# Two transformer layers with cross attention and experts: all loops written out, the projections in the order keys, values, queries, and unread matmuls in attention's first and last group

## The diff under test

All `Fori` loops become Python loops, so that every round is written out with constants. In `project`, keys come first and each chunk waits only for the context columns that it reads; then the values, with the turning of the next batch's context between them and that of the tokens after the fourth pair of tiles; then the queries. The layer norm of the tokens is cut into three parts between other work. The loads of the context move from GpSimd's queue to SyncE's, ahead of a batch's stores; keys and values are stored before queries. In `attend`, `keep_busy` issues pairs of matmuls whose results nobody reads: three pairs after each of the first 30 maximum runs, one pair per key tile in the last group. The first group's maxima are turned into bank 2. Biases of the routed experts are loaded earlier, and the rows for them are scattered 4, 6, 6, 6, 6, 4, 0, 0 per step where it was 4 each.

```diff
-                            pe.wait_ge(t_done, b * NTB + TB + 1)
-                            n = 0
-                            for kind, half, chunks in COMBOS:
-                                if (kind, half) == ("q", 0):
-                                    turn_tokens(b)
...
+                            for n in range(NKC):
+                                _, k0, kn = CHUNKS[n]
+                                pe.wait_ge(t_done, turn_of(b, -(-(k0 + kn) // (2 * P)) - 1) + 2)
+                                part(b, n, w_key, cxT)
                             if more:
                                 pe.wait_ge(c_in, (b + 1) * 32)
...
                                 if more:
                                     turn_context(b + 1, t2)
+                                if t2 == MID:
+                                    if not more:
+                                        pass_over(pe, t_ready, B * NTB, MID + 1)
+                                    turn_tokens(b)
+                            pe.wait_ge(t_done, token_turn_of(b, C - 1) + 2)
+                            for n in range(NKC, NCH):
+                                part(b, n, w_query, xnT)
...
-                        with sp.Fori(0, B - 1) as b:
+                        def store(b):
+                            store_parts(b, "k")
                             sp.wait_ge(v_done, (b + 1) * KT + 1)
                             sp.dma_start(vals[l][bass.ds(b * NG, NG)].rearrange("g p n -> p g n"),
                                          vst[:].rearrange("p g t j d -> p g (t j d)")).then_inc(v_out, 16)
+                            store_parts(b, "q")
+
+                        for b in range(0, B - 1):
+                            sp.wait_ge(t_ready, b * NTB + NTB)
+                            load_context(sp, b + 1, c_in)
                             store(b)
...
+                        def keep_busy(banks, r):
+                            for x in range(DUO):
+                                rows_ = slice(x * HALF, x * HALF + STACK)
+                                nc.tensor.matmul(banks[x], qst[r][rows_, 0, 0:P], kst[r][rows_, 0, 0:BANK], start=True, stop=True)
...
+                                    if not runs and j == 1:
+                                        if t == 0:
+                                            pe.wait_ge(run_free, NU * MAXES + NRS)
+                                        keep_busy([run[1 - TURN_SLOT][:, x, :] for x in range(DUO)], r)
...
+                        unread = [score[0][:, :], score[1][:, :]]
                         for n in range(MAXES):
                             max_run(0, 0, n)
-                        turn_max(0, 0)
+                            for _ in range(3):
+                                keep_busy(unread, 0)
+                        turn_max(0, 2)
                         pe.wait_ge(loaded[1], LOADS)
                         for n in range(EARLY):
                             max_run(1, 1, n)
+                            for _ in range(3):
+                                keep_busy(unread, 0)
...
-                        with pe.Fori(1, LOOPS - 1) as i:
+                        for i in range(1, LOOPS - 1):
                             for r in range(RING):
                                 step(RING * i + r, r, MAXES, LOADS * (i + 1 + (r + 2) // RING), True)
```

More of the change, by code:

```diff
@@ L154, in xattn_moe_kernel @@
         NORM = 2 * TT + 7
[L156 to L174, removed]
@@ new lines, in norm_parts, with spread, variance, apply @@
+        def norm_parts(dve, step, xt, xn, stats, mom, sd, var_ready, sd_ready, batch):
+            def spread():
+                for t in range(TT):
+                    step.mark(nc.vector.bn_stats(stats[:, t, :], xt(t)))
+            def variance():
+                step.settle()
+                step.mark(nc.vector.tensor_tensor(mom[:, 0], stats[:, :, 1], stats[:, :, 4], ALU.add))
+                step.mark(nc.vector.tensor_tensor(mom[:, 1], stats[:, :, 1], stats[:, :, 4], ALU.subtract))
+                step.link(nc.vector.tensor_tensor(mom[:, 2], stats[:, :, 2], stats[:, :, 5], ALU.add))
+                step.mark(nc.vector.tensor_scalar(mom[:, 3], mom[:, 0], 0.5, None, ALU.mult))
+                step.mark(nc.vector.tensor_tensor(mom[:, 4], mom[:, 1], mom[:, 1], ALU.mult))
+                step.link(nc.vector.tensor_scalar(sd[:, 0], mom[:, 2], 1.0 / D, EPS, ALU.mult, ALU.add))
+                nc.vector.scalar_tensor_tensor(sd[:, 1], mom[:, 4], 0.25, sd[:, 0], ALU.mult, ALU.add).then_inc(var_ready, 1)
+            def apply():
+                dve.wait_ge(sd_ready, batch + 1)
+                step.link(nc.vector.reciprocal(sd[:, 3], sd[:, 2]))
+                for t in range(TT):
+                    step.mark(nc.vector.tensor_scalar(xn[:, t, :], xt(t), mom[:, 3, t:t + 1], sd[:, 3, t:t + 1],
+                                                      ALU.subtract, ALU.mult))
+                assert step.n == NORM
+            return spread, variance, apply
@@ L177, in xattn_moe_kernel, with layer_norm @@
+        def layer_norm(*args):
+            for part in norm_parts(*args):
+                part()
         class Quad:
@@ L291, in project, with turn_of, token_turn_of, pass_over @@
                 NTB = TB + C
+                MID = 3
+                NKC = ENDS[C - 1]
                 PAIR = [range(2 * t2, min(2 * t2 + 2, KT)) for t2 in range(TB)]
                 COLS = [(2 * t2 * P, min(2 * P, NKEY - 2 * t2 * P)) for t2 in range(TB)]
+                def turn_of(b, t2):
+                    return b * NTB + t2 + (C if t2 > MID else 0)
+                def token_turn_of(b, c):
+                    return (b + 1) * NTB + MID + 1 + c
+                def pass_over(eng, count, before, n):
+                    eng.wait_ge(count, before)
+                    eng.sem_inc(count, n)
                 with nc.Block() as block:
@@ L329, in _ @@
                         first.ones(nc.gpsimd, ones_set)
[L330 to L334, removed]
+                        if l:
                             pool.wait_ge(ones_set, 3)
[L336 to L339, removed]
+                            for b in range(1, B):
+                                bring_back(b)
                     @block.sync
@@ L347, in _, with store_parts @@
                                              ).then_inc(arrived, 16)
-                        def store(b):
+                        def store_parts(b, of):
                             for m, (kind, half, _) in enumerate(COMBOS):
+                                if kind != of:
+                                    continue
                                 sp.wait_ge(k_done, b * NCH + ENDS[m] + 1)
@@ L370, in _ @@
                     def _(pe):
-                        def bank_free(b, s):
-                            pe.wait_ge(t_done, b * NTB + max(s - 1, 0) + 1)
                         def turn_context(b, t2):
-                            bank_free(b, t2)
+                            at = turn_of(b, t2)
+                            pe.wait_ge(t_done, at + 1 if t2 == 0 else at)
                             for t in PAIR[t2]:
@@ L387, in turn_tokens @@
                             for c in range(C):
-                                bank_free(b, TB + c)
+                                pe.wait_ge(t_done, token_turn_of(b, c))
                                 for t in range(TT):
-                                    last = nc.tensor.transpose(tps[(TB + c) % 2][:, t * P:(t + 1) * P],
+                                    last = nc.tensor.transpose(tps[(MID + 1 + c) % 2][:, t * P:(t + 1) * P],
                                                                xn[:, t, c * P:(c + 1) * P], ident[:])
@@ L400, in keys_as_values, with part @@
                             return last
-                        def step(b, more):
-                            pe.wait_ge(t_done, b * NTB + TB + 1)
-                            n = 0
-                            for kind, half, chunks in COMBOS:
-                                if (kind, half) == ("q", 0):
-                                    turn_tokens(b)
[L409 to L417, removed]
+                        def part(b, n, lhsT, rhs):
+                            m, k0, kn = CHUNKS[n]
+                            half = COMBOS[m][1]
+                            pe.wait_ge(k_done, b * NCH + max(n - KB + 1, 0) + 1)
+                            kn += kn % 2
+                            product(kps[n % KB][:, 0:kn], lambda h, c: lhsT[h][:, c, half * P:(half + 1) * P],
+                                    lambda h, c: rhs[h][:, c, k0:k0 + kn]).then_inc(k_ready, 1)
+                        def step(b, more):
+                            for n in range(NKC):
+                                _, k0, kn = CHUNKS[n]
+                                pe.wait_ge(t_done, turn_of(b, -(-(k0 + kn) // (2 * P)) - 1) + 2)
+                                part(b, n, w_key, cxT)
                             if more:
```

(108 more changed lines are left out.)

24 lines of the change are left out of this document (1 added, 23 removed).

## The computation

```python
x = x + xattn0(layernorm(x), ctx, ctx)   # K and V both ctx @ Wq.T
x = x + ffn0(layernorm(x))               # 8 experts, top 2 by a softmax gate, and a shared gated FFN
x = x + xattn1(layernorm(x), ctx, ctx)   # Wq, Wk, Wv, Wo with biases
x = x + ffn1(layernorm(x))               # 8 gated experts, all weighted ("golden" routing)

def xattn(q, k, v):                      # per layer
    Q, K, V = split(q @ Wq), split(k @ Wk), split(v @ Wv)
    attn = softmax(Q @ K.T / sqrt(16))
    return merge(attn @ V) @ Wo
```

## Where the time went without the edit

| what | us |
|---|---|
| median of three runs | 2279.3 |
| the profiled execution's own time | 2295.35 |
| its span | 2293.7 |
| TensorE (PE) busy | 2006.5 (87%) |
| VectorE (DVE) busy | 1483.3 (65%) |
| ScalarE (ACT) busy | 1212.5 (53%) |
| GpSimd (POOL) busy | 282.7 (12%) |
| mean granted TensorE clock | 0.912 of full speed |

### Profiler output for the unedited kernel

How to read it: one execution, slowest core, us unless ns; L and a number is a source line. 1 busy time by engine, 2 the same in 40 slices (tenths; PEclk the granted TensorE clock), 3 DMA queues, 4 the chain that set the end, 5 groups by cost and what they waited for, 6 DMA issues and landing times. The chain is left out here.

```text
span 2293.7 us, 36708 instructions
## 1 busy us (share of the span) xinstructions
PE 2006.5 (87%) x11628; PEld 1148.6 (50%) x11629; DVE 1483.3 (65%) x2072; ACT 1212.5 (53%) x2311; POOL 282.7 (12%) x310
## 2 busy tenths in 40 slices
PE   6877999999999968778768779999999998789999
PEld 5742333333333257667557523333433332578888
DVE  4676888787887055455445777887868880654444
ACT  3414777676777522233323157777767776323332
POOL 2010000000000003512461100000000000023232
PEclk9977999899999679989879779999989997799999
DMA  5685525252532040252156835352525320200001
GB/s 192 258 206 135 73 45 78 41 79 41 79 50 32 21 127 28 75 167 82 62 199 232 203 46 68 50 79 41 79 41 79 45 37 23 60 14 28 14 14 37
DMA packets 101995, 187.11 MB, mean 82 GB/s; under 512 B 30072, under 2 KB 66280, under 8 KB 101712
## 3 DMA queue, kind: packets, MB, share of 16 engines
q1 hardware_dynamic: 93888, 158.31, 32.8%
q0 software_dynamic: 7952, 26.75, 3.2%
HBM read 114.41 MB, written 70.07 MB: 80 GB/s over the span
## 5 line engine op out<-in xcount | busy, mean ns | idle before, releaser
L876 DVE TENSOR_REDUCE a_part_max<-a_run 128x2 f32<-128x1024 f32 x768 | 908.0, 1221 | 199.5 <-PE a_run L721 199.1
L848 ACT ACTIVATE a_prob<-a_score 128x512 f32<-128x512 f32 (+1 forms) x1664 | 870.8, 600 | 308.1 <-PE a_score L777 307.8
L777 PE MATMUL a_score<-a_qst,a_kst 50*128 50x512 f32 (+1 forms) x1664 | 626.8, 470 | 66.3 <-ACT a_max_rows L829 21.4
L777 PEld LDWEIGHTS a_score<-a_qst,a_kst 50*128 50x128 f32 (+1 forms) x1664 | 275.4, 189 | 588.9 <-ACT a_prob L848 474.6
L721 PE MATMUL a_run<-a_kst,a_qst 48*128 48x512 f32 (+1 forms) x2048 | 520.5, 421 | 26.1 <-DVE a_part_max L876 22.6
L758 PE MATMUL a_o_ps<-a_prob,a_va 128*17 128x512 f32 (+1 forms) x3328 | 465.8, 633 | 3.2 <-ACT a_prob L848 1.4
L721 PEld LDWEIGHTS a_run<-a_kst,a_qst 48*128 48x128 f32 x2048 | 253.6, 198 | 95.9 <-DVE a_part_max L876 65.4
L658 POOL TENSOR_TENSOR a_max_cols<-a_neg_max,a_zero 128x16 fp32r<-128x16 f32 x32 | 7.2, 223 | 1138.0 <-DVE a_neg_max L886 1138.0
L146 PE MATMUL p_kps<-p_cxT,p_wp 128*128 128x512 f32 (+1 forms) x384 | 98.7, 422 | 36.2 <-DVE p_parts L561 16.5
L1769 DVE TENSOR_TENSOR golden_hidden<-golden_sg,golden_ups 128x512 f32<-128x512 f32 x64 | 43.9, 688 | 127.4 <-PE golden_ups L146 83.6
L1720 ACT ACTIVATE golden_sg<-golden_gps 128x512 f32<-128x512 f32 x64 | 38.3, 598 | 147.2 <-PE golden_gps L146 147.0
(11 more groups left out here) (253 smaller groups left out, 1901.8 us busy)
## 6 DMA issues: line engine op xcount, KB each, us to landing
a_kst<-kparts SPq DMA_DIRECT2D x192, 200.1 KB, 7.3
kparts<-p_parts SPq DMA_DIRECT2D x32, 800.5 KB, 5.5
vals<-p_vst SPq DMA_DIRECT2D x8, 1768.0 KB, 9.3
a_va<-vals SPq DMA_DIRECT2D x32, 442.0 KB, 10.5
cx<-in_ctx POOLq DMA_DIRECT2D x8, 1536.0 KB, 11.3
a_qst<-qparts SPq DMA_DIRECT2D x192, 64.0 KB, 7.5
qparts<-p_parts SPq DMA_DIRECT2D x32, 256.0 KB, 2.5
sorted_in<-so_nothing POOLq DMA_DIRECT2D x1, 5120.0 KB, 26.0
```

The source lines that it names most:

```text
L777: nc.tensor.matmul(bank[0:kn, :], kst[r][at, j // DUO, k0:k0 + kn], qst[r][at, j // DUO, :], start=True, stop=True).then_inc(s_ready, 1)
L848: nc.scalar.activation(prob[(t % 2 if t < KT - 1 else 2) * G + j][0:kn, :], score[(r + t * G + j) % NS][0:kn, :], ACT.Exp, scale=SCALE).th ...
L876: ins = nc.vector.reduce_max(part_max[r][:, at:at + DUO, a], run[n % NRS][:], AX_X)
```

## On the chip

New time over old: 0.9618, so faster.

The kernel after took 2200.3 us (median of four runs, 2197.35 to 2215.8); the kernel before, run beside it, took 2287.4 us (2274.75 to 2306.55). The ratio is 0.9618, with a 95% interval of 0.9539 to 0.9696: 3.8% faster. The profiled execution has a span of 2214.0 us at a mean granted clock of 0.949, where it was 2293.7 us at 0.912.

What follows compares the result with a forecast made beforehand. The prediction took TensorE to set the pace in attention's middle, with attention nearly half of the span. Its terms, 26 + 5 + 12 + 22 + 8 = 73 us off 2279, gave 2206 us, between 2172 and 2245.

Steps and rivals of the forecast that it cites:

- Edges of attention's loops: Attention's middle: 38 exponentials missing in three windows, read as hardware loop edges, cost 26 us; written-out loops return most.
- Loops of the other stages: Hardware loops outside attention: writing them out should add about 5 us of gain.
- Projections: Both layers' projections: new order attacks waits on split queries (13.0 us) and layer 1's context (11.3 us); 22 us gained.
- The last groups: Each layer's last attention group: unread matmuls hold the clock, worth 16 us, counted as 12 as one pair may not suffice.
- The first scores: Start of attention: 19.6 us wait for maxima rows shrinks by 8 us, as the loads of two groups start sooner.
- cost nothing, as foreseen: First group of attention: filler matmuls should cost nothing while the clock is high, since VectorE sets the pace there.
- The strongest way to end slower: Context loads behind SyncE's stores (48 us), unread pairs outlasting reductions at 1.2 GHz (36 us), only loop edges won: 2332 us.

## Looking back

### Why the prediction held in its sum, and which of its steps did not

The forecast was 2206 us between 2172 and 2245, and the kernel took 2200.3 us, down from 2287.4. The sum was made of five terms. Two came true in size, one of them by a mechanism that was only partly seen, and the other three missed, in both directions: 13 us too little for the other loops, 7 and 12.5 us too much for the last groups and the first scores. That these misses cancel almost to nothing is luck. (Attention, taken for nearly half of the span, is 57% of it, which does not enter the sum.)

**The main cause: writing out the loops.** With nothing changed but the 16 loops written out, the kernel took 2231.9 us against 2287.7 us: 56 us, nearly two thirds of the gain. In the profiled runs 16.5 + 19.5 = 36 us of that came from the middles of attention (532.9 and 532.8 us, 549.4 and 552.3 before) and 14 us from the routed experts (148.1 for 162.2).

**Edges of attention's loops (forecast 26 us, measured 29 us between the two traces).** The step read missing exponentials in windows one loop body apart as the cost of the loop's edges. Place and size were right, and what an edge costs has two parts that the step did not tell apart. The middle of a layer (from its first score to its last maximum run) takes 532.5 us or so when undisturbed. On top of that come, first, waits of TensorE of 3.0 to 3.4 us with no releaser at the jumps back, two in each layer, 12.7 us in all, and second, stretches of 7 to 20 us at a granted clock of 1.2 GHz. With attention's loops put back into the kernel after, two such stretches, 27 us together, and two waits of 1.2 us made a middle of 545.8 us, so each microsecond at the low clock costs about (13.3 - 2.4) / 27 = 0.40 us; the one stretch of 13.7 us in the kernel after cost 0.50 us for each, and one with TensorE's loop alone 0.36. Before, layers 0 and 1 had 24 and 37 us at the low clock behind their first 13 us, some 25 us of cost, and 51 of these 61 us began at the four jumps back; after, 14 and 0. Waits and low clock make 37 us, as much as stood above two undisturbed middles.

The 3 us waits are fetches, and they hang on where the loop's code lies, not on there being a loop. With TensorE's code in the kernel before moved by 128 instructions they were gone, and the packets that fetch instructions fell from 34 to 17 in layer 0's middle. With the loops put back into the kernel after they were absent in both layers; with that kernel moved by 128 they came back in layer 1, with 34 packets there, and stayed away in layer 0, with 16. The Trainium skill states in "Runtime: NRT & Kernel Launch", section "Instruction fetch mechanics", that instructions are fetched in blocks of 16 KiB and that a taken branch whose target isn't in the window that is held forces a fetch before execution goes on. The 34 packets of 0.56 MB, 16.4 KB each, and the waits of 3 us agree. The page also says that there is no instruction cache that benefits from spatial locality; here the measurement decides otherwise, as a loop in three rounds fetched 16 packets where the written-out code took 26, and none at all in its second and third round.

So what written-out loops give back is no fixed price of a loop. In the kernel before they gave 36 us in the middles, more than the 26 forecast. With all of attention's loops put back into the kernel after, it took 2213.4 us, 13 us more and not 26, and with TensorE's loop alone 2202.8 us, no more at all.

**Where the low clock comes from is half settled.** The eight profiled kernels have 16 middles, ten of them with TensorE's loop, and so 20 jumps back. At 12 of these TensorE idled for 1.2 to 3.4 us, and each time the granted clock fell to 1.2 GHz, from 1.8 us before the end of the idle time to 2.5 us behind it. At the other 8 it did not idle, and the clock stayed high. These twelve are the only idle times of over 0.8 us in all sixteen middles, behind each one's first score. This is what goes together in eight single traces; that the idle time brings the low clock is the likely reading of it. Six of the twelve are the fetches told above. The other six are waits of 1.2 to 1.3 us for ScalarE, which stands still for 2.1 to 2.2 us at its own jump back. They are why the kernel moved by 128 instructions gained nothing in its middles: the fetches were gone, but at all four jumps back the clock still fell to 1.2 GHz, and its time stayed at 2293.4 us against 2294.4. In the kernel after with attention's loops put back, layer 1 had ScalarE's stops and 20 packets on the second fetching queue, and layer 0 had no stop and 10 packets, so these stops look like fetches of ScalarE's code; no run put back or moved ScalarE's loop alone, and that is not shown. The remaining 7 low stretches (6 in the ten middles with the loop, 1 in the six without) are open: each began 4.3 to 4.5 us behind a group's first score, with no idle time out of the ordinary ahead of it, while the loads of a group ran. In the Trainium skill, "TensorE: Matmul & The Clock Gate", Part 1, it is said that the default state is throttled and that activity releases the throttle. The twelve idle times agree with it; the seven others do not fit it plainly, such as the one left in the kernel after, with the engine shown busy for 5.00 of 5 us at 1.2 GHz.

**Loops of the other stages (forecast 5 us, measured 18).** This term was mis-sized. With only the loops written out the routed experts alone gave 14 us and layer 1's projections another 4 us. The step counted a few edges, but here nearly every round paid: in the routed experts before, TensorE had 23 waits without a releaser, 9.6 us in all, and one of 6.2 us for ScalarE. After, the first are 3 waits and 1.0 us and the other is gone, and from the first round's turning to the last it took 109 us for 129. With only the loops written out one wait without a releaser is left, of 0.2 us, so the 23 were the loop's, and they are 9 of the 14 us; that they come from expert indices in registers is likely and not shown apart, and the other 5 us are not traced.

**Projections (forecast 22 us, measured 6.1 + 19.6 = 25.7).** Of the 25.7 us 4 are the loops', so the new order made about 22, as forecast. The cause was right in part: the 13.0 us of waiting for the split queries are gone. The load of the context is not: 11.3 us in one wait became 7.4 + 4.2 us in four, because the loads, now on SyncE's queue, stand behind the stores of the batch before (in layer 1 one was issued at 1147.4 us, just when the stores of the queries had been, and TensorE waited 5.9 us for it). What made up for it were shorter waits for the split keys (27.0 us before, 16.2 after) and the split context (12.3 and 7.2).

**The last groups (forecast 12 us, measured 5.1 between the traces).** This step failed: one pair of unread matmuls per key tile does not hold the clock reliably. With them the last group ran at 1.2 GHz in layer 0 (61.4 us, the longest of all traces) and at 2.4 GHz in layer 1 (46.4 us). Without them, in the kernel before with only the loops written out, it was the other way round: 46.3 and 53.0 us. Without them in the kernel after it was 47.2 and 53.0 us, and the whole kernel took 2205.0 us, with a ratio that can't be told from that with them (0.9621 and 0.9618, each give or take 0.7 to 0.8%). The mean over eight such groups each, in all kernels, is 48.8 us with them and 50.6 without, a hint of 2 us a layer that these runs don't settle.

**The first scores (forecast 8 us less, measured 4.5 us more).** This step failed too. It took for granted that the loads of the next groups start sooner because the values are stored before the queries. But these loads also wait for the queries' stores, which now come last (SyncE waited 11.1 us for them, 4.7 before): in layer 0 the first load was issued 14.7 us after the first maximum run before and 16.6 us after, and the first score came 32.2 and 32.6 us behind that load. So the loads began 2 us later, the maxima rows stood behind them as they had, and the first score came later by as much. The wait for the rows itself fell from 19.6 to 14.7 us in all, but that gained nothing. The unread matmuls there, three pairs per maximum run, did keep TensorE mostly at 2.4 GHz during the maxima, where without them it was at 1.2 GHz; but VectorE sets the pace there, 9.5 us of idling for the rows followed in layer 0, and the first scores after it ran at 1.2 GHz as before (0.79 us for one). They also cost nothing, as foreseen: 50.5 and 46.5 us without them, 49.2 and 45.9 with them.

The strongest way to end slower had been context waits of 48 us and unread matmuls that cost 36 us at the low clock. The context waits were 11.6 us, and the unread matmuls ran with the clock high for most of the time.

### What to carry to other kernels

A long hardware loop may be free or cost some us at each jump back, by nothing but where its code lies. So judge it by the waits at the jumps back and the instruction fetches of this very build: those of TensorE with no releaser, and those of the other engines that TensorE then waits for. Expect the cost to change when code ahead of the loop changes. If the program can be written out at all, that removes the lottery. Where the granted clock falls, price the stretch by the clock's rows, look for a short idle time at its start, and do not count on dummy matmuls to keep the clock up until two runs with and without them show it.

### What the runs showed of the hardware

- The same loop code, moved by 128 instructions, fetched 17 packets where it had fetched 34, and lost its 3 us waits.
- At 12 jumps back TensorE idled for 1.2 to 3.4 us, and a stretch of 7 to 20 us at 1.2 GHz began at each; at the 8 jumps back without such an idle time none began.
- With 128 semaphore increments at TensorE's start its first matmul came at 20.8 us in place of 4.6, so each increment took 0.13 to 0.16 us, where I had expected them to hide behind a wait of 13 us.
- TensorE was at 1.2 GHz for 14 us while the trace shows it busy all of that time, during a group's loads, and at 2.4 GHz in the next 5 us, when they had ended.
